# Gated cross-attention and eight experts on one core: a normalisation in two parts, other steps for some transposes, and another start of the first expert

## The edit

In the attention, the normalisation of a group is cut after the reciprocal: the transpose of the sums and the reciprocal stay in their step, and the second transpose and the multiplication go one step later. The context transposes move from steps 43, 44, 45 of 64 to 44, 45, 47, the projections q 0 and k 0 from 47, 48, 49 and 51, 52, 53 to 48, 49, 51 and 52, 53, 55, and the statistics of the next entry's layernorm from steps 9 to 14 to 14 to 18. In the first expert, the load queue holds the second chunk of w1, the first of w2 and the copy into the output until all six gathers have landed; VectorE normalises and splits the rows by halves of three tiles; and PE's transposes of these rows move into each of the four code variants.

```diff
@@ -113,8 +113,8 @@
     PLAN = [((0, 1, 3), "q", 1, 0), ((4, 5, 7), "k", 1, 0), ((11, 13), "v", 1, 0)]
     PLAN += [((16, 17, 19), "q", 2, 0), ((20, 21, 23), "k", 2, 0), ((24, 25, 27), "q", 3, 0), ((28, 29, 31), "k", 3, 0)]
     PLAN += [((32, 33), "v", 2, 0), ((35, 36), "v", 3, 0)]
-    PLAN += [((s,), "x", c, 1) for c, s in enumerate((37, 39, 40, 41))] + [((s,), "c", c, 1) for c, s in enumerate((43, 44, 45))]
-    PLAN += [((47, 48, 49), "q", 0, 1), ((51, 52, 53), "k", 0, 1), ((60, 61), "v", 0, 1)]
+    PLAN += [((s,), "x", c, 1) for c, s in enumerate((37, 39, 40, 41))] + [((s,), "c", c, 1) for c, s in enumerate((44, 45, 47))]
+    PLAN += [((48, 49, 51), "q", 0, 1), ((52, 53, 55), "k", 0, 1), ((60, 61), "v", 0, 1)]
     HEAD = [("x", c) for c in range(CT)] + [("c", c) for c in range(CKT)] + [("q", 0), ("k", 0), ("v", 0)]
     BASE = (B - 1) * BT
     ROUTE = [BASE + r for r in (86, 102, 114)] + [BASE + 16 * b + 78 for b in range(3, B)]
@@ -396,7 +396,7 @@
                     write_parts(i)
                 for i in read_at.get(s, []):
                     stack(i)
-                u = s - TURN - WEIGH - NORM - 1
+                u = s - TURN - WEIGH - NORM - 2
                 if 0 <= u < TILES and u % GT == GT - 1:
                     g = u // GT
                     sp.wait_ge(att_done, g + 1)
@@ -440,7 +440,7 @@
             pool.wait_ge(keep["made"], MADE)
             deviation(0)
             for s in range(LAST):
-                if s % BT == 16 and s // BT + 1 < B:
+                if s % BT == 20 and s // BT + 1 < B:
                     deviation(s // BT + 1)
                 u = s - TURN
                 if 0 <= u < TILES and u % HG == HG - 1:
@@ -779,11 +779,13 @@
                 dve.wait_ge(score_full, s + 1)
                 dve.tensor_reduce(top[g % 2][:, n:n + 1], score_bank[s % 2][:], AX_X, ALU.max).then_inc(top_done, 1)
 
-            def normalise(g):
+            def turn_sums(g):
                 dve.wait_ge(weighed, (g + 1) * T)
                 dve.transpose(sumT[:], sum_bank[:]).then_inc(norm, 1)
                 dve.wait_ge(norm, 3 * g + 1)
                 dve.reciprocal(rinv[:], sumT[:].rearrange("p (q d) -> p q d", d=D)[:, :, 0]).then_inc(norm, 1)
+
+            def normalise(g):
                 dve.wait_ge(norm, 3 * g + 2)
                 dve.transpose(rinvT[:], rinv[:].unsqueeze(2).to_broadcast([P, S // D, D])).then_inc(norm, 1)
                 dve.wait_ge(norm, 3 * g + 3)
@@ -857,7 +859,9 @@
                     row_max(s)
                 u = s - TURN - WEIGH - NORM
                 if 0 <= u < TILES and u % GT == GT - 1:
-                    normalise(u // GT)
+                    turn_sums(u // GT)
+                if 0 < u <= TILES and u % GT == 0:
+                    normalise(u // GT - 1)
                 for i in at_step.get(s if s < 0 else s - 1, []) if s else []:
                     if FILLS[i][1:] == ("q", 0, 0):
                         weights_low(2)
@@ -873,9 +877,9 @@
                             dve.tensor_reduce(nan_row[:], nan_acc[:], AX_X, ALU.add).then_inc(nan_s, 1)
                 b, q = s // BT + 1, s % BT
                 if 0 <= s and b < B:
-                    if q in range(9, 9 + T):
-                        layernorm_stats(b, q - 9)
-                    if q == 14:
+                    if q in range(14, 14 + T):
+                        layernorm_stats(b, q - 14)
+                    if q == 18:
                         layernorm_sums(b)
                     if q == 28:
                         layernorm_deviation(b)
@@ -1061,6 +1065,9 @@
                 wait_apart(sp, keep, res_done, e * ST, 0)
                 b2row = b2[e:e + 1] if isinstance(e, int) else b2[bass.ds(e, 1)]
                 sp.dma_start(b2b[:], b2row.to_broadcast([P, C])).then_inc(b2_in, 16)
+                if isinstance(e, int) and e == 0:
+                    for k in range(ST):
+                        sp.wait_ge(rows_in[k], 16)
                 for c in range(CH):
                     if c < CH - 1 or more:
                         load_w1(*((e, c + 1) if c < CH - 1 else (e + 1, 0)))
@@ -1204,6 +1211,9 @@
 
             def products(e, more, used):
                 banks = [k for k in DOWN_ORDER if k in TILE_PLACE[:used]]
+                if e == 0:
+                    for n in range(TF):
+                        turn(0, n)
                 up(e, 0, banks)
                 up(e, 1, banks)
                 down(e, 0, banks)
@@ -1249,8 +1259,6 @@
             filled = [pe.value_load(keep["tiles"][0:1, e:e + 1], min_val=0, max_val=ST) for e in range(E)]
             pe.wait_ge(b1_turned, 1)
             pe.wait_ge(index_made, 1)
-            for n in range(TF):
-                turn(0, n)
             for e in range(E):
                 expert(e, e < E - 1)
 
@@ -1338,15 +1346,16 @@
                 s = c % 2
                 dve.tensor_tensor(w2l[s][:, k, :], w2s[:, k, :], f32(w2h[s][:, k, :]), ALU.subtract).then_inc(w2l_done, 1)
 
-            def normalise(e):
-                wait(dve, t_full, e * TF, 0)
-                for k in range(ST):
+            def normalise(e, tiles=range(ST)):
+                if tiles[0] == 0:
+                    wait(dve, t_full, e * TF, 0)
+                for k in tiles:
                     wait(dve, rows_in[k], e * 16, 16)
                     dve.tensor_scalar(xn[:, k, :], xg[:, k, 0:C], xg[:, k, C:C + 1], xg[:, k, C + 1:C + 2],
                                       ALU.subtract, ALU.mult).then_inc(xn_done, 1)
 
-            def turned(e):
-                for n in range(TF):
+            def turned(e, pieces=range(TF)):
+                for n in pieces:
                     c, half = n % CT, n // CT
                     bank = first_bank[n] if isinstance(e, int) and e == 0 else up_bank[n % 2]
                     cols = slice(half * HALF, (half + 1) * HALF)
@@ -1476,8 +1485,9 @@
             set_bias(0)
             for k in range(CT):
                 w1_low(0, 0, k)
-            normalise(0)
-            turned(0)
+            for half in range(2):
+                normalise(0, range(half * TH, (half + 1) * TH))
+                turned(0, range(half * CT, (half + 1) * CT))
             expert(0, True)
             with dve.Fori(1, E - 1) as e:
                 expert(e, True)
```

## The program it belongs to

```python
def reference(x, ctx_768, g_xattn, g_ffn, ...):
    # attention: x (8, 512, 512), ctx_768 (8, 512, 384), 16 heads of 32
    q = (query @ Wq + bq).reshape(B, Nq, H, D).transpose(0, 2, 1, 3)
    k = (key_value @ Wk + bk).reshape(B, Nkv, H, D).transpose(0, 2, 1, 3)
    v = (key_value @ Wv + bv).reshape(B, Nkv, H, D).transpose(0, 2, 1, 3)
    attn = jnp.clip(jnp.einsum('bhqd,bhkd->bhqk', q, k) * scale, -CLAMP, CLAMP)
    attn = jax.nn.softmax(attn, axis=-1)
    attn = jnp.where(jnp.any(jnp.isnan(attn)), 1.0 / Nkv, attn)
    x_att = jnp.einsum('bhqk,bhkd->bqhd', attn, v).reshape(B, Nq, Cq) @ Wo + bo
    ...
    # experts: E = 8, hidden 2048, C = 768 rows of room for each expert
    probs = jax.nn.softmax(x_flat @ router_w.T, axis=-1)
    chosen_e, chosen_p = jnp.argmax(probs, axis=-1), jnp.max(probs, axis=-1)
    pos = (place of the row among those of its expert); kept = pos < C
    buf = zeros(E, C, D).at[chosen_e, pos_c].add(x_flat * kept)
    h = jax.nn.gelu(jnp.einsum('ecd,edf->ecf', buf, w1) + b1[:, None, :], approximate=False)
    eo = jnp.einsum('ecf,efd->ecd', h, w2) + b2[:, None, :]
    y = eo[chosen_e, pos_c] * (chosen_p * kept)[:, None]
    ...
    x = x + jnp.tanh(g_xattn[0]) * attention(layernorm(x), ctx_768)
    x = x + jnp.tanh(g_ffn[0]) * experts(layernorm(x))
```

## The kernel as it stood

| | |
|---|---|
| median of 3 runs | 1936.61 us (1935.03 to 1937.86) |
| the profiled execution's own time | 1935.74 us |
| its span in the trace | 1933.8 us |
| PE busy | 1798.7 us (93%) |
| DVE (VectorE) busy | 1164.6 us (60%) |
| ACT (ScalarE) busy | 752.9 us (39%) |
| mean granted TensorE clock | 0.966 |

### Profiler output for the unedited kernel

One profiled execution on the slowest core, in us unless ns is written; L12 is line 12 of the kernel. 1 busy time (PEld: TensorE's weight loads), 2 busy tenths in 40 slices (PEclk: granted clock), 3 DMA queues, 4 the chain that ended last, 5 costly groups with the idle time before them and its releaser, 6 DMA issues. The chain is left out here.

```text
span 1933.8 us, 27243 instructions
## 1 busy us (share of the span) xinstructions
PE 1798.7 (93%) x10349; PEld 1347.6 (70%) x10349; DVE 1164.6 (60%) x2041; ACT 752.9 (39%) x1425; POOL 371.0 (19%) x289
## 2 busy tenths in 40 slices
PE   3899999999999999999994899999999999999997
PEld 2555555555555555655773898998898988998995
DVE  3767666676767676587774644655384646566531
ACT  2254444444444444443331433432253423443320
POOL 1133322323233233223001011111111101111001
PEclk9899999999999999999995899999999999999999
DMA  6454544354545443444544552433252423433200
GB/s 212 132 137 132 148 117 133 107 144 121 158 121 143 117 130 84 129 129 133 170 150 115 176 182 79 138 108 126 66 160 77 138 75 113 126 117 126 89 22 33
DMA packets 127994, 237.43 MB, mean 123 GB/s; under 512 B 16712, under 2 KB 21448, under 8 KB 127825
## 3 DMA queue, kind: packets, MB, share of 16 engines
q1 hardware_dynamic: 120144, 214.36, 37.0%
q0 software_dynamic: 7712, 21.09, 3.5%
HBM read 176.35 MB, written 71.63 MB: 128 GB/s over the span
## 5 line engine op out<-in xcount | busy, mean ns | idle before, releaser
L780 DVE TENSOR_REDUCE top<-score_bank 128x1 f32<-128x512 f32 x512 | 347.5, 687 | 274.8 <-PE score_bank L554 274.4
L682 ACT ACTIVATE prob<-turn_bank 128x512 f32<-128x512 f32 x512 | 301.1, 597 | 401.7 <-PE turn_bank L565 401.0
L424 POOL TENSOR_SCALAR prob<-prob 128x2048 f32<-128x2048 f32 x128 | 244.2, 1908 | 589.0 <-ACT prob L682 589.0
L1300 ACT ACTIVATE gel<-up_bank,b1s 128x384 f32<-128x384 f32 x256 | 148.9, 582 | 437.4 <-PE up_bank L1167 437.3
L554 PE MATMUL score_bank<-ks,qs 96*128 96x512 f32 x512 | 232.8, 456 | 35.1 <-DVE top L780 20.7
L1399 DVE CAST hh<-gel 128x768 fp32r<-128x768 f32 x128 | 72.2, 564 | 261.7 <-ACT gel L1300 260.1
L554 PEld LDWEIGHTS score_bank<-ks,qs 96*128 96x128 f32 x512 | 98.6, 193 | 171.9 <-issue 103.9
L565 PE MATMUL turn_bank<-qs,ks 97*128 97x512 f32 x512 | 206.8, 404 | 1.5 <-DMA qs<-shift_dram 1.5
L1167 PE MATMUL up_bank<-gTh,w1l 128*128 128x256 f32 (+1 forms) x1024 | 181.6, 299 | 12.7 <-issue 12.5
L1167 PE MATMUL up_bank<-gTl,w1h 128*128 128x256 f32 (+1 forms) x1024 | 180.5, 298 | 0.0
L1167 PE MATMUL up_bank<-gTh,w1h 128*128 128x256 f32 (+1 forms) x1024 | 180.5, 298 | 0.0
(11 more groups left out here) (238 smaller groups left out, 2419.1 us busy)
## 6 DMA issues: line engine op xcount, KB each, us to landing
w1s<-in_L_ffn_w SPq DMA_DIRECT2D x32, 1024.0 KB, 5.0
w2s<-in_L_ffn_w SPq DMA_DIRECT2D x32, 1024.0 KB, 5.2
qs<-parts_q SPq DMA_DIRECT2D x96, 256.0 KB, 4.0
ks<-parts_k SPq DMA_DIRECT2D x96, 256.0 KB, 4.8
xn<-in_x SPq DMA_DIRECT2D x8, 1024.0 KB, 6.3
parts_q<-qh SPq DMA_DIRECT2D x32, 256.0 KB, 2.1
parts_q<-ql SPq DMA_DIRECT2D x32, 256.0 KB, 2.2
parts_k<-kh SPq DMA_DIRECT2D x32, 256.0 KB, 2.8
```

What stands on the lines that cost most here:

```text
L424: pool.tensor_scalar(prob[n % QUADS][:], prob[n % QUADS][:], 1.0, EXP_FLOOR, ALU.min, ALU.max).then_inc(clipped, 1)
L682: act.activation(prob[n % QUADS][:, j, :], turn_bank[u % 2][:], ACT.Exp).then_inc(exp_done, 1)
L780: dve.tensor_reduce(top[g % 2][:, n:n + 1], score_bank[s % 2][:], AX_X, ALU.max).then_inc(top_done, 1)
L1300: act.activation(gel[f % 2][:, half * HALF:(half + 1) * HALF], up_bank[n % 2][:, 0:HALF], ACT.Gelu, bias=b1s[:, c * FT + f:c * FT + f + 1] ...
```

## Timing with the edit

Run time went down by 1.4%.

The kernel went from 1937.23 us (median; 1935.03 to 1938.45) to 1908.51 us (1906.57 to 1913.98): ratio 0.9858, 95% interval 0.9835 to 0.988, some 28 us faster. The forecast was 1914 us.

A forecast was written before the change was run, and what follows sets the result against it. PE was taken to bound both places; attention 14 + 6 + 8 = 28 us less 12 us of added waits, net about 15, plus 8 at the first expert: 23 us off 1936.6, predicted 1914 us, range 1898 to 1928.

The forecast's parts named there:

- The clock has a price of its own: Attention, behind PE's 2.3 us wait: low granted clock costs 1 to 3 us an entry, some 10 us; 8 us come back.
- That the moved transposes bring it: Attention: context transposes brought behind the normalisation; most of the third one's 16.1 us wait goes, counted as 14 us.
- The split at work: Attention: a row maximum passes between the normalisation's halves; about a third of 17.8 us of short waits goes, 6 us.
- The waits added: Attention: weighing waits for the later multiplication, q 0 for its bank; two waits an entry, 0.64 to 1 us each, 12 us back.
- The first expert: Start of the first expert: earlier gathers and transposes within the variants, 4 us each, net 8 us off.
- earlier rows: First expert: gathers alone, without loads beside them, land some 4 us earlier.
- code that arrives while PE waits: First expert: transposes within the variants let the branch's code arrive while PE waits for rows, another 4 us.

## Review

### Why the prediction was right in sum, and where its steps were not

The measured time fell by some 28 us, from 1937.23 to 1908.51. Its main cause is the normalisation in two parts: with that alone the kernel took 1917.5 us against 1934.7 on the same chip, 17 us less. The second cause is PE's transposes of the first expert's rows inside the code variants: alone they shortened the stretch from the experts' index to PE's steady products for the first expert to 23.2 us, where it took 29.3 to 31.8 us in five traces that leave this start unchanged. The other moves gave nothing that can be measured alone: the context transposes and projections at later steps came to 1.0006 of the time before (0.9981 to 1.003), and with the loads held behind the gathers that stretch took 32.8 us.

Five middle batch entries of one trace of each kernel show how (mean us of one; the clock's price is PE's busy time in stretches of about 1 us, each times one minus its granted clock):

| kernel | an entry | PE idle | price of the low clock |
|---|---|---|---|
| before | 103.4 | 4.8 | 2.1 |
| normalisation in two parts alone | 100.5 | 4.1 | 0.3 |
| transposes and projections moved alone | 102.4 | 5.4 | 0.0 |
| PE kept busy in the long wait | 101.5 | 2.7 | 0.0 |
| the whole change | 99.9 | 3.5 | 0.0 |

The price differs from execution to execution: in two more traces with the attention as before an entry took 102.7 and 103.1 us, with a price of 1.4 and 1.6.

- **The clock has a price of its own: right, and about the size forecast.** The prediction read that behind PE's 2.3 us wait for VectorE the granted clock fell to about half (1.2 of 2.4 GHz) and put 8 us on getting most of that loss back. With PE made busy during that same wait, by work that is thrown away, the clock stayed at 1.00 and the kernel was faster by 0.42% (0.19 to 0.65%), 8 us. In the table the price is 2.1 us an entry, the larger share of the 3.5 us that an entry gained; by the two other traces it is about half. The Trainium skill, "TensorE: Matmul & The Clock Gate", Part 1, section "What's actually happening", says that the throttled state is the default and that activity releases the throttle. The trace agrees for this wait: more work in it gave 1.00 behind all seven of them.
- **That the moved transposes bring it: wrong.** Before the change PE's third transpose of the context waited 16.1 us in seven entries, and the prediction took most of that, and of the clock's loss, as won by bringing the transposes to later steps. With the moves alone the long wait and the low clock behind it did go, but PE's waits for row maxima grew from 17.8 to 30.9 us, because the normalisation, still whole (0.71, 0.25, 0.71 and 0.69 us in a row), now stood before them. VectorE's order decided, not PE's: as long as these four instructions run in one piece, PE waits for whatever stands behind them. Nor do the moves add a measurable gain to the split: 0.9893 of the time before with the split alone, 0.9885 with the moves beside it, each with an interval of about 0.005 on either side.
- **The split at work: its share too small in the forecast.** The prediction let 6 of the 17.8 us of waits for row maxima go; 9.7 went. With the split alone the third context transpose still waited 2.1 us in all seven entries, yet the waits for row maxima fell from 17.8 to 5.6 us and the clock fell in two entries, where it fell in six before and in five in the two other traces. The shorter waits elsewhere and the less frequent fall of the clock are both measured, the latter in one execution; why the clock holds in one entry and falls in another behind an equal wait stays open.
- **The waits added: about right.** The prediction set 12 us against the gain for the later multiplication and for the bank that q 0 takes (and rounded 28 less 12 to about 15). After the change q 0 waited 8.5 us in all (7 times 1.2) and the weighing 6.0: 14.5 us. The three waits that remain sum to 22.6 us where two made 33.9. Over the whole way from 100 us to the index, with smaller waits that came in, PE's idle time fell by 7.4 us (54.5 to 47.1) and its busy time by 12.1 (892.7 to 880.6): together the 19.5 us that the attention and the router gained in the trace (15 forecast).
- **The first expert: right in sum, wrong in both terms.** The prediction gave 4 us to earlier rows and 4 us to code that arrives while PE waits; the stretch gained 7.8 us. That the two terms meet this sum is luck: the runs gave nothing to the first and 6 to 8.6 us to the second. Holding the loads back did bring the rows 3 us sooner (14.4 us behind the index in place of 17.4), but PE's instruction waits ahead of the products (waits for nothing that the profile shows) grew from 5.3 to 8.9 us. With the transposes inside the variants PE takes its branch while no rows are there yet, and no instruction wait was left between transposes and products. The Trainium skill, "Runtime: NRT & Kernel Launch", section "Instruction fetch mechanics", says that a taken branch to a target outside the fetched pages forces a fetch before execution goes on. The trace agrees: of the two waits, one of 2.9 us stood right behind the branch and one of 2.4 us two products later, and both were gone once the branch came first. That they are such fetches is inferred from this; the profile does not show what PE waited for.
- **Why the loads' part adds nothing on top.** After the whole change the first half of the rows was normalised at 1036.5 us, but PE's first transpose came at 1039.12, behind an instruction wait; then PE waited 2.54 us more for the second half, which VectorE takes up only after it has split the first. The first products started 18.5 us behind the index, against 18.8 us with the loads as they were, and ran at the low clock (1.63 us for four at a granted 0.50, against 0.93 us at 1.00).

### What to carry to other kernels

Where PE waits for an in-order engine, look at what that engine does in one piece ahead of the awaited instruction: cutting a chain of dependent instructions so that others pass between its parts was worth 17 us here, while moving the waiting work alone only moved the wait. Price an idle gap of PE with the granted clock behind it, and test that price by filling the gap with work that is thrown away. A branch whose code comes late was hidden here by taking it before the data was there, not by hurrying the data.

### What was not expected of the hardware

- A wait of the same 2.1 us left the granted clock at 1.00 in five entries of seven and let it fall in two, in one and the same execution.
- In the trace after, the profile shows PE without idle time from 757 to 783 us, yet its granted clock was 1.00 up to 769 us and 0.51 from there to 783. Just ahead of the fall PE ran score products and three groups of twelve products of 8 columns each (128x8, 1.4 to 1.6 us a group). The trace before has the same fall at the same work (0.50 from 785 to 791 us). So not every fall stands behind an idle gap, and this one the change did not touch.
- Instruction waits of PE behind the first expert's branch were 2.9 and 2.4 us with the DMA engines nearly quiet (share 0.03) and about 4.5 us each while loads ran at 318 GB/s (share 0.84), in one execution each; that the loads make them longer is not shown.
